# k-nearest-neighbour message passing: the last mixing tile transposed by DMA instead of by TensorE

### What does this kernel compute?

```python
# x: (2, 256, 512), ctx: (2, 512, 512), w: (2, 256, 256); K = 8
sq = jnp.sum(xyz * xyz, axis=1)
d2 = sq[:, :, None] + sq[:, None, :] - 2.0 * jnp.einsum('bdn,bdm->bnm', xyz, xyz)
_, idx = jax.lax.top_k(-d2, k)
idx_t = jnp.transpose(idx, (0, 2, 1))[:, None, :, :]
for i in range(NUM_BLOCKS):          # 4 blocks
    shortcut = points
    p = _lrelu(points)               # slope 0.01
    g = _group_point(p, idx_t)       # the 8 neighbours of each point
    c = jnp.einsum('oi,bin->bon', w_center[i], p)
    gn = jnp.einsum('oi,bikn->bokn', w_neighbor[i], g)
    points = (c + gn.sum(axis=2)) / (K + 1.0) + shortcut
```

### Which lines change?

The last mixing tile also goes through a DMA transpose and the ScalarE copy that the other seven have. Its self addition is made by VectorE right after the choice, with a semaphore of its own; VectorE makes both ahead of T's tails of batch 0. GpSimd's tails of the second weight wait for that addition. TensorE loses the mixing tile, and makes the heads of both halves of U of batch 0 ahead of the tails of both.

```diff
-    DMA_TILES = [list(range(NT)), [0, 1, 2]]
-    PE_TILES = [[r for r in range(NT) if r not in DMA_TILES[b]] for b in range(B)]
+    DMA_TILES = [list(range(NT)), list(range(NT))]
@@ sync
-                    sp.wait_ge(self_added, n + 1)
+                    if n == B * NT - 1:
+                        sp.wait_ge(last_self_added, 1)
+                    else:
+                        sp.wait_ge(self_added, n + 1)
                     sp.dma_start_transpose(left_t[:, n, :, :], left[:, n, :]).then_inc(turned[b][i], 16)
@@ gpsimd
             add_self(1, 2)
+
+            pool.wait_ge(last_self_added, 1)
             wt_tails(1)
@@ scalar
-            for i, r in enumerate(PE_TILES[1]):
-                mix_copy(i, r)
+            turned_copy(1, 3)
@@ vector
+            def add_last_self():
+
+                n = B * NT - 1
+                own = left[:, n, (NT - 1) * P:NT * P]
+                ve.wait_ge(left_ready, n + 1)
+                ve.tensor_tensor(own, own, taken_bf[:, :], ALU.add).then_inc(last_self_added, 1)
...
             choose(1, 2)
+            choose(1, 3)
+            add_last_self()
             t_tails(0, FIRST)
-            choose(1, 3)
             t_tails(1, FIRST)
@@ tensor
             mixed_heads(0, 0, u_ps[0][0])
+            mixed_heads(0, 1, u_ps[0][1])
             mixed_tails(0, 0, u_ps[0][0])
-            mixed_heads(0, 1, u_ps[0][1])
+            mixed_tails(0, 1, u_ps[0][1])
             pe.wait_ge(row_copied[1], 1)
-            mix_tile(0, 3)
-            mixed_tails(0, 1, u_ps[0][1])
             pe.wait_ge(t_head_ready[1], H)
```

More of the change, by code:

```diff
@@ L91, in knn_message_passing @@
         norms_ps = [bank[7], bank[2]]
-        mixt_ps = bank[7:8]
         t_ps = [bank[2:4], bank[0:2]]
@@ L127, in knn_message_passing @@
         self_added = sem("self_added")
+        last_self_added = sem("last_self_added")
         turned = [[sem(f"turned{b}{r}") for r in DMA_TILES[b]] for b in range(B)]
-        mixt_done = sem("mixt_done")
         mix_copied = sem("mix_copied")
@@ L262, in turned_copy @@
                 se.activation(mix[:, b, :, r * P:(r + 1) * P], left_t[:, b * NT + r, :, :],
[L263 to L268, removed]
                               ACT.Relu, bias=margin[:, :], scale=TAKEN_SCALE).then_inc(mix_copied, 1)
@@ L515, in column_norms @@
                           stop=True).then_inc(norms_done[b], 1)
[L517 to L526, removed]
             def products(b, layer, m, parts, start, stop):
```

### What does the profiler show before the change?

The page is one execution under the profiler, slowest core; times in us unless marked ns, Lnnn a source line. Parts: engine busy times, 40 slices in busy tenths (PEclk is TensorE's granted clock), DMA queues, the critical chain, the costliest instruction groups (busy, mean ns, idle before and its releaser), DMA issues.

```text
span 76.7 us, 1130 instructions
## 1 busy us (share of the span) xinstructions
PE 73.3 (96%) x412; PEld 62.4 (81%) x412; DVE 60.0 (78%) x94; ACT 46.3 (60%) x86; POOL 17.1 (22%) x29
## 2 busy tenths in 40 slices
PE   5999999999999999999999999999999999999960
PEld 4679968998899987788888888898888888988850
DVE  0069899999999999677699978779997768999440
ACT  6299999999497977956725074881409295410000
POOL 5200005699999980000000000000000000000000
PEclk9999999999999999999999999999999999999999
DMA  0899996002433332000000000000000000000752
GB/s 17 286 300 309 380 392 226 12 0 52 85 68 68 75 76 58 0 9 0 4 0 0 0 0 0 0 0 0 0 0 9 0 0 0 0 0 0 274 183 90
DMA packets 6757, 5.70 MB, mean 74 GB/s; under 512 B 4064, under 2 KB 4832, under 8 KB 6752
## 3 DMA queue, kind: packets, MB, share of 16 engines
q1 hardware_dynamic: 6752, 5.64, 23.3%
HBM read 3.67 MB, written 1.05 MB: 62 GB/s over the span
## 4 chain that ended last, share of the span: by engine, by line
PE 91%; DMA 4%; ACT 1%; DVE 1%; issue 0%
PE pair L567 38%; PE pair L492 19%; PE pair L555 14%; PE pair L531 7%; PE pair L560 7%; DMA xyz<-ctx_dram 4%; PE pair L514 2%; PE pair L508 2%; ACT xyz_head L232 1%; DVE feat L443 1%; PE pair L522 0%; PE pair L525 0%
## 5 line engine op out<-in xcount | busy, mean ns | idle before, releaser
L567 PE MATMUL pair<-mix,t_head 128*128 128x512 f32 (+1 forms) x68 | 17.5, 379 | 0.0
L567 PE MATMUL pair<-mix,t_tail 128*128 128x512 f32 (+1 forms) x68 | 17.5, 378 | 0.0
L567 PEld LDWEIGHTS pair<-mix,t_tail 128*128 128x128 f32 x68 | 12.3, 188 | 2.3
L567 PEld LDWEIGHTS pair<-mix,t_head 128*128 128x128 f32 x68 | 12.1, 189 | 2.3 <-issue 0.2
L301 ACT ACTIVATE act_head<-feat 128x512 fp32r<-128x512 f32 x12 | 7.5, 626 | 10.0 <-DVE feat L432 9.9
L555 PE MATMUL pair<-wt_parts,act_head 128*128 128x512 f32 x48 | 11.9, 391 | 0.0
L437 DVE TENSOR_TENSOR act_tail<-act,act_head 128x512 fp32r<-128x512 f32 x12 | 8.3, 692 | 3.8 <-ACT act L302 3.7
L492 PE MATMUL pair<-xyz_head 128*128 128x256 f32 (+1 forms) x32 | 10.7, 350 | 0.0
L555 PEld LDWEIGHTS pair<-wt_parts,act_head 128*128 128x128 f32 x48 | 8.8, 188 | 1.7
L294 ACT ACTIVATE t_head<-pair 128x512 fp32r<-128x512 f32 x12 | 6.5, 595 | 6.1 <-PE pair L560 6.1
L492 PE MATMUL pair<-xyz_tail,xyz_head 128*128 128x256 f32 (+1 forms) x32 | 9.8, 310 | 0.0
(11 more groups left out here) (53 smaller groups left out, 98.5 us busy)
## 6 DMA issues: line engine op xcount, KB each, us to landing
xyz<-ctx_dram SPq DMA_DIRECT2D x8, 256.0 KB, 4.6
feat<-x_dram SPq DMA_DIRECT2D x2, 512.0 KB, 8.2
out_dram<-feat SPq DMA_DIRECT2D x3, 256.0 KB, 2.0
wt<-wt_dram SPq DMA_DIRECT2D x1, 512.0 KB, 7.0
out_dram<-feat SPq DMA_DIRECT2D x2, 128.0 KB, 1.7
left_t<-left SPq DMA_TRANSPOSE x7, 2.5
```

Source lines behind the costliest of these rows:

```text
L567: mm = pe.matmul(ps[:, cols], part[:, b, m, t * P:(t + 1) * P], mix[:, b, m, cols], start=(start and m == 0), stop=(stop and m == NT - 1))
```

### How fast was the old version?

| | |
|---|---|
| time, median of 3 runs | 78.82 us (78.75 to 79.17) |
| profiled execution | 78.49 us, span 76.7 us |
| PE busy | 73.3 us (96%), 412 matmuls |
| DVE busy | 60.0 us (78%) |
| ACT busy | 46.3 us (60%) |
| POOL busy | 17.1 us (22%) |
| chain of waits that ended last | PE 91%, DMA 4%, ACT 1%, DVE 1% |
| granted clock of TensorE | 0.998 |

### What happened to the run time?

New time over old: 1.0085, so slower.

The kernel after the change takes 79.29 us (median of 20 runs, 78.77 to 79.94), the kernel before in the same series 78.55 us (78.12 to 79.17). The ratio is 1.0085, with a 95% interval of 1.0062 to 1.0109: slower by 0.67 us of 78.55, between 0.49 and 0.86.

A forecast was written before the change was run, and what follows sets the result against it. The prediction took the kernel to be bound by TensorE where the change acts. It summed -0.5 on TensorE, +0.6 stall, +0.2 wait for the copy and +0.1 late landing to 0.4 us: 79.2 us, range 78.8 to 79.8.

The forecast's parts named there:

- taking the five bf16 products off TensorE gives nothing: In U of batch 0: removing them frees 0.5 us on TensorE, against a stall put at +0.6 us.
- The tails were foretold: T's tails of batch 0, 1.21 us more after VectorE's addition, ready at 29.8 us instead of 28.05.
- The addition on VectorE: Last tile's self addition over 128 bf16 columns, estimated at 0.2 us from the 0.68 us of 512, ending at 28.6.
- the rest of the kernel did move rigidly: From U of batch 1 on TensorE hardly waits, so a shift there should reach the end almost whole.
- TensorE's own work was put 0.1 us longer than before: TensorE's tails of U of batch 0 end at about 31.65 us, already 0.1 us behind the kernel before.
- The copy of the last tile: ScalarE's copy of the transposed tile starts at 31.07 us, lasts 0.72 us and ends at 31.8.
- The 0.1 us added for a late landing: Last transpose, issued only 1.2 us behind the one ahead; landings take 2.4 to 3.2 us, so 0.1 us was added.
- From the end of that copy to TensorE's first weight load: Copy ends at 31.8 us, U of batch 1 starts at about 31.85 to 31.9, 0.3 us later than before.
- 0.2 and 0.1: Before U of batch 1: +0.2 us wait for the transposed tile's copy, and +0.1 us for a late landing.
- That the reordering itself does the harm: Experiment rival: the stall for T's tails is the cause; stretch stays 4.6 to 4.7 us, ratio 1.007 to 1.009; no chance given.
- That a transpose costs time merely by existing: Experiment rival: each DMA transpose costs some 0.2 to 0.3 us by itself; four give ratio 1.009 to 1.015; no chance given.

### Why was the prediction right, and where its steps missed?

**The main cause.** The last mixing tile became available to TensorE later than TensorE's own work ended. In the kernel after, the chain of waits runs over SyncE's issue of the transpose ahead (1.19 us), the last transpose (2.48 us from issue to landing), ScalarE's copy (0.73 us) and 0.25 us more to TensorE's product. TensorE spends 0.70 us without a weight load there, and U of batch 1 starts 4.71 us after U of batch 0 instead of 4.12; the first product of the second block comes 8.47 us after U of batch 0 begins instead of 7.90. When the last copy read a transpose that had already landed (so that tile held another tile's values), this longer distance was 7.90 us with everything else of the change in place, exactly as before, and with the last transpose left out altogether it was 7.96. The wait is thus worth 0.51 to 0.57 us by the traces, nearly the whole or the whole of the 0.57 that the change added. From U of batch 1 to the end both kernels take 45.15 us, so the delay reaches the end whole. The timed loss was 0.67 us, ratio 1.0085 (1.0062 to 1.0109).

**The direction and the path of the delay: right.** The prediction said that taking the five bf16 products off TensorE gives nothing, because T's tails of batch 0, which VectorE now makes after the choice, hold TensorE up by about as much, and that the transposed tile then comes later still. Both waits stand in the trace. The tails were foretold 2.37 us after U of batch 0 begins and TensorE took them up at 2.32 (28.14 to 30.46). Counted as the prediction counted, from the end of the eight head products (2 x 0.91 us from 28.14, 29.96), that is a stall of 0.50 us where 0.55 to 0.6 was foretold; the gap of 0.62 us between weight loads is another measure of it. The addition on VectorE took 0.23 us (0.2 estimated), and the rest of the kernel did move rigidly. Slower had a chance of 0.50, and within 0.5% had 0.44, so this was no confident forecast of the sign.

**The size: the terms gave 0.4 us, the loss was 0.67 us (0.49 to 0.86).** The predicted 79.2 us lies close to the measured 79.29 by luck in part, because the kernel before measured 78.55 us in the long series and not the 78.82 that the sum was added to. Term by term:

- TensorE's own work was put 0.1 us longer than before, with 0.5 us freed and a 0.6 us stall. With the wait for the transpose taken away, the second block began 7.90 us after U of batch 0, and 7.96 with the transpose left out altogether, against 7.90 before. This part of the change is 0 to 0.06 us longer, not 0.1.
- The copy of the last tile was to start 3.64 us after U of batch 0 begins, and started 3.76 us after. The 0.1 us added for a late landing had the right size and mostly the wrong reason. The transpose was issued 0.11 us late, because SyncE was still issuing the transpose ahead; it landed 2.48 us after its issue, at the upper end of the 2.4 to 2.5 of all eight.
- From the end of that copy to TensorE's first weight load 0.05 to 0.1 us were allowed, as the 0.07 us between 31.48 and 31.55 in the trace of before. It took 0.23 us (32.62 to 32.85), and 0.23 us again with VectorE's order put back (32.76 to 32.99). In both of these TensorE takes a second semaphore instruction after the one for the copy, 0.11 us later (32.66 and 32.77; 32.80 and 32.91), for waits that had long been met; in the kernel before a single one ends with the copy. So by the trace 0.11 of the extra 0.16 us comes from where the change left the wait for the copied row. The prediction did not look at TensorE's waits. A kernel with that wait elsewhere was not run.

The first does not bear on the total, since U of batch 1 begins when the copy is done and not when TensorE's own work is; it bears on how the total divides. The second came out at 0.12 for 0.1. The third, 0.16 us too small against the 0.07 of before, is the largest miss, and with the first it makes the wait of U of batch 1 after TensorE's own work 0.51 to 0.57 us, where the prediction had 0.2 and 0.1. The traces' total, 0.57 to 0.59 us, lies within the timed 0.49 to 0.86.

**What the rivals came to.** That the reordering itself does the harm is refuted. With the two reorderings alone, the tile still on TensorE, the kernel took 0.999 of before (0.9952 to 1.0027), and the second block began 7.80 us after U of batch 0 instead of 7.90, since the mixing tile filled the time in which TensorE would wait for T's tails. The tails came 2.20 us after U of batch 0 began (27.56 to 29.76), sooner than the 2.32 us of the kernel after, where VectorE has the addition to make as well: in a stall the bf16 products cost at most a small part of the 0.5 us that they cost where they stood. Each reordering was also needed by the DMA route: with TensorE's order put back the ratio was 1.0152 (8.80 us to the second block), with VectorE's put back 1.0235 (9.43 us). That a transpose costs time merely by existing is refuted too: four more that nobody waited for gave 1.0011 (0.9971 to 1.0051).

**What stays open.** The kernel whose last copy waited for no transpose was timed at 1.0043 (1.0009 to 1.0076) though its distance to the second block is that of before; by the times alone only about half of the loss went away with the wait. Without the eighth transpose it was 1.0001 (0.9965 to 1.0038). Runs of one kernel scatter by about 1 us, and in the profiles U of batch 0 began anywhere from 27.32 to 28.14 us. The 0.71 us between the profiles of before and after come from the first products, which ran at the lower clock level until 4.68 us in one and until 6.53 in the other, and took 0.81 us longer there. So I take the 0.4% for scatter of what comes ahead of U of batch 0; that was not shown for the timed runs. Nor was it tried what the kernel takes when the wait for the copied row stands where it costs nothing.

### What carries over to other kernels?

Before work is moved off a bound engine, draw the latency of its new route beside the old one: here 0.5 us of TensorE was exchanged for a route of 3.6 us from VectorE's addition to the product (issue, landing, copy, hand-over), and the last tile has no slack for it, while seven earlier tiles do. When a stall is known, look for work of the bound engine that can be placed inside it; the same reordering with the tile kept on TensorE made that part of the trace 0.10 us shorter than before. Compare such kernels by the distance between two events in the trace that enclose the change, as single spans differed by 0.7 us ahead of it, and choose events at which the engine runs steadily in every kernel: by its first weight loads, one right behind a wait and one in steady running, that gain would have read 0.19 us. When an instruction is taken out or moved, look where its waits end up: one more semaphore instruction behind the wait that ends last took 0.11 us here.

### What did the runs show of the hardware that was not expected?

SyncE is occupied 1.19 us by issuing one transpose of a 128x512 bf16 tile, nearly half of the 2.4 to 2.5 us from issue to landing, and four in a row took it 5.2 us. Two transposes wanted within 1.2 us are thus set apart by the issuing engine alone: the last was ready to go at 29.28 us and went at 29.39. The Trainium skill, "DMA: Bandwidth & Descriptors", in the section "Issuing engines are not separate DMA queues", says that an engine's time to start a DMA is usually small beside the transfer itself. This trace differs for the transpose, with 1.19 us of issue beside 2.48 us to landing, and the measurement decides.

TensorE took up its next weight load 0.23 us after the recorded end of the copy it waited for, in two kernels, against 0.07 us before. Of that, 0.11 us lie between the starts of two semaphore instructions (32.66 and 32.77; 32.80 and 32.91), the second of which waits for nothing any more. In the kernel whose copy read a landed transpose the same two, at 31.55 and 31.66, passed while products were running, and cost nothing.

Two profiled executions differed by 0.81 us over the same twelve products near the start (4.18 to 6.28 us, 4.21 to 7.12). TensorE's higher clock level is on record from 4.68 us in one and from 6.53 in the other, after the same fifteen products on constants in both.
